# First rows and Wq of layer 0 loaded during the key and value stage, and 38 filler transposes in place of 90

### What does this kernel compute?

```python
# x: (4, 2048, 512), ctx: (4, 154, 512), tau: (4,), delta: (4, 154)
def cross_attention(x):                       # 16 heads of width 32
    q = split_heads(layernorm(x) @ Wq.T + bq)
    k = split_heads(ctx @ Wk.T + bk)
    v = split_heads(ctx @ Wv.T + bv)
    s = (q @ k.T * tau + delta) / sqrt(32)
    return x + merge_heads(softmax(s) @ v) @ Wo.T + bo

x = cross_attention_0(x)
x = x + experts(layernorm(x))                 # top 8 of 32, capacity 512
x = cross_attention_1(layernorm inside, x)
x = x + light(x) + heavy(512 rows of each batch that the routing picks)
```

### Which lines change?

The buffers for group 0 of the rows and for the raw Wq of layer 0 are now allocated around both the key and value stage and the token stage. The key and value stage issues their five loads (four of 256 KB, one of 1,024 KB) right after its own input loads. The token stage of layer 0 uses the two buffers and waits on the semaphores that belong to them; it has no such loads of its own. The fillers at its begin are 38 instead of 90. The token stage of layer 1 is as before, with its own loads and 90 fillers.

```diff
@@ -215,6 +215,9 @@
             load_kv_inputs(nc, sp, a, 0, k, s)
             sp.dma_start(delta[:], a["delta"].rearrange("b n -> (b n)").partition_broadcast(P)
                          .rearrange("p (b n) -> p b n", b=B)).then_inc(s["delta_in"], 16)
+            for t in range(TG):
+                sp.dma_start(c["x_turn"][:, t, :], rows(a["x"], 0)[:, t, :]).then_inc(c["x_first"][t], 16)
+            sp.dma_start(c["x_sum"][:], a["WqT0"].rearrange("(k p) n -> p k n", p=P)).then_inc(c["wq_first"], 16)
             sp.wait_ge(s["zeroed"], 1)
             for l in range(2):
                 sp.dma_start(scr[f"vt{l}"].rearrange("b t d -> t b d"),
@@ -291,13 +294,13 @@
         bq, bo = sb("bq", [P, DC]), sb("bo", [P, D])
         kst = sb("kst", [KROWS, GROUPS, HG * KEYS], F32R)
         vm, vt = sb("vm", [P, D]), sb("vt", [TROWS, D])
-        x, xbo = sb("x", [P, TG, D]), sb("xbo", [P, TG, D])
+        x, xbo = c["x_turn"] if gate else sb("x", [P, TG, D]), sb("xbo", [P, TG, D])
         xnT = [sb(f"xnT_{part}", [P, DC, D], F32R) for part in ("high", "low")]
         oT = [sb(f"oT_{part}", [P, 6, D], F32R) for part in ("high", "low")]
         qhigh, qlow = (sb(f"q_{part}", [P, 2, D], F32R) for part in ("high", "low"))
         qT = sb("qT", [P, 2, D])
         stack = sb("stack", [KROWS, 2 * HG, D], F32R)
-        xs = sb("xs", [P, TG, D])
+        xs = c["x_sum"] if gate else sb("xs", [P, TG, D])
         pr = sb("pr", [P, 4, KEYS, HG])
         pTm, pTt = sb("pTm", [P, 2, HG, D]), sb("pTt", [TROWS, D])
         negmax, total, inv = (sb(n, [P, UNITS, HG]) for n in ("negmax", "total", "inv"))
@@ -324,7 +327,7 @@
         block = ctx.enter_context(nc.Block())
         W_IN = 16 * 3
         T_BANK, A_BANK, B_BANK = 3, 6, 7
-        FILL = 90
+        FILL = 38 if gate else 90
         FIRST = (T_BANK, 0, 1, 2)
         APART, BASE, SHARED = 170, (2, 854), (3, 0)
         flat = ps[:].rearrange("p b n -> p (b n)")
@@ -420,9 +423,10 @@
 
         @block.sync
         def _(sp):
-            for t in range(TG):
-                sp.dma_start(x[:, t, :], rows(x_in, 0)[:, t, :]).then_inc(s[f"x_first{t}"], 16)
-            sp.dma_start(xs[:], a[f"WqT{l}"].rearrange("(k p) n -> p k n", p=P)).then_inc(s["wq_in"], 16)
+            if not gate:
+                for t in range(TG):
+                    sp.dma_start(x[:, t, :], rows(x_in, 0)[:, t, :]).then_inc(s[f"x_first{t}"], 16)
+                sp.dma_start(xs[:], a[f"WqT{l}"].rearrange("(k p) n -> p k n", p=P)).then_inc(s["wq_in"], 16)
             with nc.allow_non_contiguous_dma(reason="biases by partition"):
                 sp.dma_start(bq[:], a[f"bq{l}"].rearrange("(k p) -> p k", p=P)).then_inc(s["w_in"], 16)
             sp.dma_start(bo[:], a[f"bo{l}"].partition_broadcast(P)).then_inc(s["w_in"], 16)
@@ -759,7 +763,7 @@
                         for t in range(TG):
                             if at == SX[t]:
                                 if not cur:
-                                    dve.wait_ge(s[f"x_first{t}"], 16)
+                                    dve.wait_ge(c["x_first"][t] if gate else s[f"x_first{t}"], 16)
                                 statistics(0, "x", i + 1, x, (t,))
                         for t in range(TG):
                             if at == NX[t]:
@@ -856,7 +860,7 @@
             def turn(i, par, prev2, prev, cur, nxt, nxt2, before, batch):
                 j = i - 2
                 if i == -1:
-                    act.wait_ge(s["wq_in"], 16)
+                    act.wait_ge(c["wq_first"] if gate else s["wq_in"], 16)
                     for k in range(DC):
                         weight_high(wq, xs, k, "wq_high")
                 if i == 0:
@@ -2417,7 +2421,6 @@
     with ExitStack() as ctx:
         c = {}
         constants(nc, ctx, c)
-        key_value_phase(nc, a, scr, c)
         with ExitStack() as part:
             def keep(name, shape, dt=F32):
                 c[name] = part.enter_context(nc.sbuf_tensor(f"c_{name}", shape, dt))
@@ -2426,7 +2429,13 @@
             with ExitStack() as gating:
                 c["logits"] = gating.enter_context(nc.sbuf_tensor("c_logits", [P, NT * E], F32))
                 c["top8"] = gating.enter_context(nc.sbuf_tensor("c_top8", [P, NT * TOPK], F32))
-                token_phase(nc, 0, a, scr, c, a["x"], scr["x1"])
+                with ExitStack() as early:
+                    for name in ("x_turn", "x_sum"):
+                        c[name] = early.enter_context(nc.sbuf_tensor(f"c_{name}", [P, TG, D], F32))
+                    c["x_first"] = [early.enter_context(nc.semaphore(f"first_x{t}_in")) for t in range(TG)]
+                    c["wq_first"] = early.enter_context(nc.semaphore("first_wq_in"))
+                    key_value_phase(nc, a, scr, c)
+                    token_phase(nc, 0, a, scr, c, a["x"], scr["x1"])
                 for name, shape, dt in (("table", [NT + 1, E, LOOK], BF16), ("base", [NT + 1, E], F32),
                                         ("slots", [NT + 1, CAP], F32), ("slot_no", [P, CC], F32),
                                         ("wgu_in", [P, DC, 2 * F], F32), ("wd_in", [P, FC, D], F32)):
```

### What does the profiler show before the change?

One profiled execution on the slowest core, in us unless ns is written; L12 is line 12 of the kernel. 1 busy time (PEld: TensorE's weight loads), 2 busy tenths in 40 slices (PEclk: granted clock), 3 DMA queues, 4 the chain that ended last, 5 costly groups with the idle time before them and its releaser, 6 DMA issues. The chain is left out here.

```text
span 3507.3 us, 55632 instructions
## 1 busy us (share of the span) xinstructions
PE 3293.3 (94%) x17470; PEld 2566.2 (73%) x17470; DVE 2753.0 (78%) x5421; ACT 1601.5 (46%) x5459; POOL 1966.6 (56%) x1822
## 2 busy tenths in 40 slices
PE   8999999999879999999999699999999959879998
PEld 5777777777557777777777577777777647668886
DVE  3788888888677777777776489999999767857775
ACT  1767766766421111111111477877887635211111
POOL 1665665665446666666666566666666533323333
PEclk9999999999889999999999899999999989989999
DMA  7345455455375666666665545555555357620111
GB/s 210 99 135 169 132 146 158 133 144 144 105 209 150 160 156 171 155 168 163 158 161 119 136 112 170 149 140 161 159 141 147 110 180 281 219 71 11 23 19 24
DMA packets 284782, 490.99 MB, mean 140 GB/s; under 512 B 54018, under 2 KB 74818, under 8 KB 283778
## 3 DMA queue, kind: packets, MB, share of 16 engines
q1 hardware_dynamic: 243698, 408.87, 38.3%
q0 software_dynamic: 32256, 77.65, 11.6%
q10 hardware_dynamic: 8592, 1.57, 0.3%
HBM read 250.32 MB, written 136.96 MB: 110 GB/s over the span
## 5 line engine op out<-in xcount | busy, mean ns | idle before, releaser
L874 ACT ACTIVATE t_pr<-ps,t_negmax 128x154 f32<-128x154 f32 x2048 | 870.3, 553 | 284.6 <-DVE t_negmax L644 280.4
L575 POOL TENSOR_TENSOR t_pr<-t_pr,t_inv 128x616 f32<-128x616 f32 x512 | 637.1, 1246 | 472.8 <-DVE t_inv L659 472.5
L874 ACT ACTIVATION_READ_ACCUMULATOR t_pr<-ps,t_negmax 128x1 f32 x2048 | 484.3, 236 | 0.0
L644 DVE TENSOR_REDUCE t_negmax<-ps 128x4 f32<-128x616 f32 x512 | 403.7, 788 | 47.0 <-PE ps L939 46.4
L667 DVE COPY t_pTm<-ps 128x512 f32<-128x512 f32 x448 | 306.0, 683 | 138.5 <-PE ps L952 138.3
L951 PEld LDWEIGHTS ps<-ident,t_pr 128*128 128x128 f32 x2048 | 315.3, 206 | 127.3 <-POOL t_pr L575 52.4
L939 PE MATMUL ps<-t_kst,t_stack 98*128 98x154 f32 x2048 | 353.5, 291 | 19.1 <-DMA t_stack<-t_q_low 9.8
L951 PE MATMUL ps<-ident,t_pr 128*128 128x128 f32 x2048 | 341.0, 289 | 17.3 <-DVE t_pTm L667 8.2
L80 PE MATMUL ps<-e_xT_high,e_wgu_high 128*128 128x512 f32 x768 | 305.0, 397 | 1.4 <-DVE e_xT_low L1450 1.4
L82 PE MATMUL ps<-e_xT_high,e_wgu_low 128*128 128x512 f32 x768 | 304.4, 396 | 0.0
L81 PE MATMUL ps<-e_xT_low,e_wgu_high 128*128 128x512 f32 x768 | 303.4, 395 | 0.0
(11 more groups left out here) (347 smaller groups left out, 8487.2 us busy)
## 6 DMA issues: line engine op xcount, KB each, us to landing
t_stack<-t_q_high SPq DMA_DIRECT2D x1016, 64.0 KB, 2.0
c_wgu_in<-in_gate_upT SPq DMA_DIRECT2D x32, 1536.0 KB, 11.5
t_stack<-t_q_low SPq DMA_DIRECT2D x512, 64.0 KB, 2.0
x_dram<-t_xs SPq DMA_DIRECT2D x32, 1024.0 KB, 8.0
c_wd_in<-in_downT SPq DMA_DIRECT2D x32, 768.0 KB, 12.9
xs_dram<-t_z SPq DMA_DIRECT2D x16, 1032.0 KB, 4.4
l_z<-xs_dram SPq DMA_DIRECT2D x16, 1032.0 KB
t_xbo<-in_x SPq DMA_DIRECT2D x16, 1024.0 KB, 6.9
```

The source lines that it names most:

```text
L575: pool.tensor_tensor(p, p, inv[:, v, :].unsqueeze(1).to_broadcast([P, KEYS, HG]), ALU.mult).then_inc(s["normed"], 1)
L644: dve.tensor_reduce(negmax[:, u, :], flat[:, at:at + HG * APART].rearrange("p (h n) -> p h n", h=HG)[:, :, 0:KEYS], AX, ALU.max, negate=Tr ...
L874: op = act.activation(pr[:, u % 4, :, h], flat[:, col:col + KEYS], ACT.Exp, bias=negmax[:, u, h:h + 1], accum_out=total[:, u, h:h + 1])
```

### How long did it take before?

| What | us |
|---|---|
| median of 3 runs | 3509.09 |
| lowest, highest | 3508.24, 3511.69 |
| the profiled execution | 3508.99 |
| its span in the profile | 3507.3 |
| TensorE busy | 3293.3 (94%) |
| VectorE busy | 2753.0 (78%) |
| GpSimd busy | 1966.6 (56%) |
| ScalarE busy | 1601.5 (46%) |

### What was expected?

It took a chain of loads and small operations, not TensorE, to bound the token stage's first 30 us. A gain of 3.9 us less about 0.7 is 3.2, giving 3505.9 us, range 3501.5 to 3509.8.

### What happened to the run time?

Run time stayed within half a per cent, down by 0.2%.

The changed kernel took 3502.76 us (median of 22 executions) against 3509.24 us for the kernel before (also 22). The ratio is 0.998 with a 95% interval of 0.9973 to 0.9986, so 4.9 to 9.5 us less.

A forecast was written before the change was run, and what follows sets the result against it.

The forecast's parts named there:

- The statistics would end 3.6 us sooner, and with them the low parts of Wq: Token stage begin: four statistics end near 52.9 us, not 56.52; GpSimd's low parts of Wq come 3.6 to 3.9 sooner.
- The gate weights would land near 66 us and no longer limit much: Evacuation of first queries, at 70.81 us before: gate weights issued at 61.5, not 63.99, land near 66.
- An early Wq would bring nothing beyond the early rows: GpSimd's split of Wq: having Wq early gains nothing more, since the split waits for the normalized rows.
- The loads would end the key and value stage 0 to 1 us later: End of key and value stage: 2 MB of loads ahead of the key stores cost 0 to 1 us.
- The fillers would end near 56 us, with a gap of 3.6 us behind the turns and perhaps half clock: TensorE ahead of the queries: 38 fillers end near 56 us, 3.6 idle; half clock costs up to 2 us.
- The sum, 3.9 less 0.7: Whole kernel: 3.9 us gained at the token stage's begin, less about 0.7, is 3.2 us, giving 3505.9.
- What the chain gains would be carried to the end: First 30 us of the token stage: gains in its chain of loads and small operations reach the kernel's end.

### Why was the prediction right, and where its size fell short?

The main cause of the gain is that the first rows are in place when the token stage begins. The change made the kernel 6.5 us faster (3509.24 to 3502.76 us, ratio 0.998, interval 0.9973 to 0.9986). It brings the first queries of the stage 4.2 us sooner after the stage's begin (16.59 us against 20.76); with only the rows loaded early 3.2 of these remain (17.60 us), with only Wq early 0.6 (20.21 us). In whole times the rows alone gave 8.7 us (3501.16 against 3509.89 us, ratio 0.9973, interval 0.9962 to 0.9984) and Wq alone 5.9 (3504.03 us), with an interval that holds no change (0.9975 to 1.0003).

The forecast was 3505.9 us, with a range of 3501.5 to 3509.8. The time lay in the range and the direction was right. The size was half of the measured one, and the chance of 0.11 for a gain of over 0.2% was low for a change that came out on that border.

- **The statistics would end 3.6 us sooner, and with them the low parts of Wq.** They ended 4.0 us sooner, at 52.56 us against 56.52, because they need no wait for the rows. The split of Wq started 4.3 us sooner, at 56.50 us against 60.84. Right, a little small: the prediction took the rows for the last wait of the split, but in the kernel before that was Wq, through its high part, 0.46 us behind the normalized rows (60.84 against 60.38).
- **The gate weights would land near 66 us and no longer limit much.** They landed at 65.1 us, and the evacuation of the first queries at 66.65 no longer waited for them. In the kernel before the products had ended at 69.58 us and the evacuation came at 70.81, so this wait had cost some 1.1 us. The landing was near the forecast, but it came about otherwise: the issue moved from 63.99 to 58.59 us, not to 61.5. Besides the 2.5 us of the five issues, the loads of the keys took SyncE 3.54 us and not 5.24, and that of bo 0.50 and not 1.10. The Trainium skill, in "DMA: Bandwidth & Descriptors", section "Queues, rings and completion order", says that each DMA engine takes the descriptors of one ring in order; the traces agree in part: from issue to landing the gate weights took 7.8 us with Wq's megabyte loaded in the token stage, and 5.8 to 6.8 over the four profiles with all five loads early, but also only 6.8 in the kernel before with 2 MB.
- **An early Wq would bring nothing beyond the early rows.** Wrong by about 1 us. This step looked only at the split. With the rows early and Wq loaded at the stage's begin, the split started 6.7 us into the stage and not 6.4, held by Wq, and the gate weights behind Wq landed 17.6 us into it and not 15.0, and held the evacuation.
- **The loads would end the key and value stage 0 to 1 us later.** They did not: the token stage began at 50.06 us against 50.05. The DMA share from 45 to 50 us rose from 0.27 to 0.61, in slack. Some tenths of a us can't be told from scatter: the two kernels with all loads in their old place began at 50.05 and 50.29 us, the six others at 49.83 to 50.75.
- **The fillers would end near 56 us, with a gap of 3.6 us behind the turns and perhaps half clock.** They ended at 56.67 us and the gap was 3.49 us. Right. The clock did fall, to 0.63 in the mean of 62 to 66 us, and the first queries paid about 1.3 us: with both gaps filled by transposes they came at 15.31 us into the stage and not at 16.59. The Trainium skill, in "TensorE: Matmul & The Clock Gate", section "Part 1: The HAM clock gate", describes just two levels, half and full rate; the trace agrees, with 0.50 and 1.00 in the windows that do not mix them, and single products of 0.63 and 0.40 us.
- **The sum, 3.9 less 0.7, fell short in size.** The 0.7 was a charge for the clock and for a later end of the key and value stage. Up to the first queries, the low parts of Wq came 4.4 us sooner, the wait for the gate weights gave 1.1 and the clock took 1.3, which makes the 4.2 us. That this is near 3.9 less 0.7 is partly luck: the clock took about twice the charge, and the end of the wait paid for most of it. The rest was not in the sum: the lead was 4.1 us at the first scores, 5.6 us at the first store of rows and 6.9 us at the last one of the stage. The clock was looked at in one gap only, and a second one lies ahead of the first scores. With transposes in both gaps, the way from the first scores to the first store took 92.1 us, against 95.5 in the changed kernel and 96.9 in the kernel before, so the clock does set part of this way. That it also gave the changed kernel its 1.5 us there is likely but not shown: from 21 to 61 us behind the first scores the granted clock was 1.00 against 0.93.
- **What the chain gains would be carried to the end.** Up to the token stage of layer 1 the profiles show it, 5.7 us of lead. But with both gaps filled a further lead of 3.9 us at the first store (166.33 against 170.22) had shrunk to 0.3 us there, so a lead is not carried as a matter of course.

The fillers are no cause of the sooner first queries by themselves. With 38 of them and the old loads these came 2 us later than before (22.71 us into the stage; part of that was a later landing of the rows). With the early loads, 38 instead of 90 are worth 0.5 us at the first queries (16.59 against 17.09). What they are worth in the whole time is open: with the early loads and all 90 fillers the kernel gained only 1.5 us (3508.36 against 3509.89 us, interval 0.9979 to 1.0012), though its first store was 5.0 us ahead (170.85 against 175.83).

What stays open, too, is how much of the 6.5 us beyond the 4.1 of the chain belongs to the change. Where the clock falls and rises differs from one profile to the next, and each kernel was profiled once. The interval (4.9 to 9.5 us) holds the 5.6 us seen at the first store. The ten executions of each partial version do not separate 1 to 3 us: of the four, only the one with the rows alone has an interval that excludes no change.

### What carries over to other kernels?

At the begin of a stage, look for the link that ends last and for the next one behind it. Here the rows, with Wq within 0.5 us of them, were the first and the gate weights the second, and moving the rows alone left 1 us on the second. The loads that went into the earlier stage were as good as free here, where DMA was busy at 0.27 in its last 5 us; compare the start of the next stage in both traces.

A gap of TensorE can cost more than its own length. Behind the gap of 3.49 us in the changed kernel the products ran at half clock, behind the one of 2.54 us at the same place in the kernel before they did not. Look at every gap that the change moves or lengthens, not only at the one beside the edit.

Before a wait that seems needless is taken out, see what the two engines do when they run side by side.

### What did the runs show of the hardware that was not expected?

- **VectorE and GpSimd side by side.** With the GpSimd subtraction (128x512, both inputs and output in SBUF) running at the same time, one VectorE normalization of 128x512 took 1487 ns in the mean instead of 542, and the GpSimd one 1395 instead of 1269. The Trainium skill, in "SBUF — State Buffer", section "Who interferes with whom", says that the two share a pair of ports, and that where a VectorE instruction uses both of its pairs, whoever issues first holds the shared one for the whole instruction while the other is blocked. The trace agrees in that each VectorE operation, at 1478 to 1504 ns, stretched to about the length of the GpSimd one.
- **The price of two half-clock stretches.** Fillers of 28 and 36 transposes in two gaps of 3.5 and 4.3 us brought the first store of rows 4.6 us sooner after the stage's begin (115.58 us against 120.16), more than the 2 to 3 us that the two stretches were thought to cost. The whole time did not show it: 3502.49 us, against 3502.76 for the changed kernel.
- **The spread of identical code.** From the begin of layer 1's token stage to the end, the same instructions took 1555.5 to 1563.1 us over eight profiles. A difference of 12.0 us between two spans thus held only 5.7 us up to that point.
